# A transformer layer on eight cores: next chunk's input loaded in pieces, two result banks woven in the third feed-forward layer, Wo inside feed-forward groups, and adds in place

## The chip, the cores and the metric

The kernel runs on all eight cores of one Trainium2 chip. Each core has five engines that run instruction streams of their own and meet by semaphores: TensorE (PE in the rows; PEld is its weight load), VectorE (DVE), ScalarE (ACT), GpSimd (POOL) and SyncE (SP). POOL and SP issue all the DMA transfers here, each as a queue in order. The metric is the time in microseconds (us) of the slowest core, from launch to end.

## The reference

The input `x` is four sequences of 4096 tokens of 1024 values. With `xn = layernorm(x)` the result is `x + attention(xn) + ffn(xn)`:

```
q, k, v = xn @ Wq.T, xn @ Wk.T, xn @ Wv.T      # 32 half heads of 32 for q and k, 16 heads of 64 for v
aw      = softmax(q k / sqrt(32))              # two maps per head
attn    = (aw[0] - lam * aw[1]) @ v            # differential attention
attn    = rmsnorm(attn) * g * (1 - 0.8 + ...)  # per head, over 64 values
attention = attn @ Wo.T
h   = silu(xn w1 * s1) * (xn w2 * s2)          # 1024 -> 4096
h   = gelu(h h1 * s3);  h = gelu(h h2 * s4)    # 4096 -> 4096, twice
ffn = h w3 * s5                                # 4096 -> 1024
```

## The kernel before

Core `c` has sequence `c//2` and, of its queries, half `c%2`: 2048 own tokens, in four chunks of 512, and 4096 keys. There are three phases.

**Phase 1** (0 to 390 us) normalizes 32 tiles of 128 tokens and projects them in eight blocks of 512. One step of `ln_steps` (L305) loads tile j+3 (`ln_load`, SP), normalizes tile j+1 (VectorE, L282), takes the statistics of tile j+2 (VectorE, L271 to L273) and turns tile j (`ln_turn`: eight transposes on TensorE, L293, and a copy by ScalarE, L299). `proj_block` (L322) issues 24 groups of eight matmuls (L366) for own blocks, 16 for the others, and calls one step of `ln_steps` after every sixth or fourth group (L401). Its k and q groups need all four turned tiles of the block, a v group one of them. In block 0 the v groups come first.

**Phase 2** (390 to 850 us) runs the first feed-forward layer of the four chunks. The first stays in SBUF, the others go to the scratch `a_scr`.

**Phase 3** (850 to 4028 us) weaves two streams on TensorE. The attention has 1024 steps: scores (L792), exponentials on ScalarE (L809), values (L827), and sums on VectorE (L847, L851, L854). The filler is the generator `ffn` (L745). For each chunk it runs `h_stage` twice (32 groups of 32 matmuls, L602, each scaled by VectorE, L613), and `w3_stage` (L661): for two output halves `dh` and four token tiles `tt` a group of 32 matmuls (L675), times a scale (L687) plus a tile of `x` (L690), stored to the scratch `f_scr` (L693). When all the heads of a chunk are done, `wo_stage` (L704) multiplies them by Wo in eight groups of eight matmuls (L716), adds the tile from `f_scr` (L726) and stores to `out` (L731). It is run between two groups of the filler (`wo_maybe`, called at L637 and L699). Ahead of `w3_stage` SP issues the load of the next chunk's input from `a_scr` as one transfer of 4 MB (L752).

What sets the order: the loop at L958 counts the time of TensorE, ScalarE and VectorE with fixed costs (`now`, `adv`) and pumps filler matmuls up to a rate (`rate`, `AHEAD`, `BEHIND`). Filler groups alternate between two PSUM banks, `psF0` and `psF1` (`f_take`); the other bank is `aux_bank`. After each unit of 16 steps a finisher (`z`, `joined`, `square`, `ms`, `last`, L876 to L933) turns sums into the normalized head; its matmuls (L881, L914) go to the other bank inside a group of 32, at place 6 to 24 (`take_pending`, L937), and ScalarE reads that bank (L886, L917). Weights for the filler come in 1 MB slices through a ring of five buffers, issued by POOL (`fetch_w`, L188); a slice's buffer is free after its last matmul (`drop_w`). `xo` is a ring of four tiles for `x` and `f_scr`, `ft` one of two tiles for results. `x_loader` (L643) is two loads ahead.

## Time and profile before

| | |
|---|---|
| three runs | 4488.51, 4030.37, 4486.79 us (median 4486.79) |
| profiled execution | 4030.12 us; span 4028.6 us on the slowest core |
| spans of the eight cores | 3998.4 to 4028.6 us, granted TensorE clock 0.981 to 0.986 |
| TensorE matmuls | 3803.1 us busy, 94% of the span |
| VectorE | 2857.5 us, 71% |
| ScalarE | 2737.0 us, 68% |
| GpSimd | 171.9 us, 4% |

The busy time of TensorE holds slow stretches too: the same matmul takes longer where the granted clock is under 1.00. Length less busy time times granted clock is what a stretch lost to waits and to the clock together.

### The profile page before, as it was taken

What the parts mean: (1) busy time and instruction counts of PE and PEld (TensorE: products, weight loads), DVE (VectorE), ACT (ScalarE), POOL (GpSimd) and SP (SyncE); (2) the same over time, 40 slices, a digit from 0 to 9 for tenths busy, and PEclk for the clock granted to TensorE, in tenths of its full rate; (3) what the DMA queues carried; (4) which work ended last, traced back from release to release, by engine and by line L of the source; (5) the groups of instructions that cost most, each with busy time, mean ns of one, the idle gap of its engine ahead of it and who ended that gap; (6) DMA issues with size and microseconds to landing.
All of it is one profiled execution on the core that took longest, in us unless ns stands there. A gap on an engine that the chain in (4) does not pass through costs nothing.

```text
span 4028.6 us, 57527 instructions; the slowest of 8 cores (3998.4 to 4028.6 us)
## 1 busy us (share of the span) xinstructions
PE 3803.1 (94%) x21229; PEld 1512.4 (38%) x21634; DVE 2857.5 (71%) x2040; ACT 2737.0 (68%) x3055; POOL 171.9 (4%) x339
## 2 busy tenths in 40 slices
PE   6999999989999997899999988999999899999998
PEld 3444444433333332333333333333333333333333
DVE  3444111258888886888888877887888788788886
ACT  2222111158888886688888866888888778888884
POOL 0000000000000000000000000000000000000000
PEclk9999999999999998999999998999999999999999
DMA  7323533246666666866666668667766696666665
GB/s 169 105 95 93 116 70 66 67 92 128 129 129 125 122 131 151 175 128 123 130 123 132 131 149 175 121 126 130 132 134 125 164 188 124 127 128 119 128 136 128
DMA packets 141122, 509.83 MB, mean 127 GB/s; under 512 B 13712, under 2 KB 62864, under 8 KB 99888
## 3 DMA queue, kind: packets, MB, share of 16 engines
q0 software_dynamic: 45744, 333.60, 46.9%
q1 hardware_dynamic: 95104, 172.53, 14.0%
q8 instruction: 178, 2.92, 0.3%
q14 instruction: 96, 0.79, 0.1%
HBM read 789.19 MB, written 50.33 MB: 208 GB/s over the span
## 4 chain that ended last, share of the span: by engine, by line
PE 86%; DMA 7%; issue 2%; DVE 2%; ACT 2%; SPq 0%; DVEq 0%; ACTq 0%; POOLq 0%
PE psF L602 43%; PE psA L827 11%; PE pM L503 11%; PE psS L792 8%; PE ppj L366 7%; PE psF L675 4%; DMA xo<-f_scr 2%; DMA wb<-w3m 2%; DMA xo<-x 1%; DMA out<-ft 1%; ACT e L809 1%; DMA xt<-x 1%; DVE acc L854 1%; PE psF L716 1%; PE psF L881 1%
## 5 line engine op out<-in xcount | busy, mean ns | idle before, releaser
L809 ACT ACTIVATE e<-psS,biasb 128x512 bf16<-128x512 f32 (+2 forms) x2458 | 2229.5, 968 | 517.4 <-PE psS L792 451.0
L854 DVE TENSOR_TENSOR acc<-acc,e 128x2048 f32<-128x2048 f32 x832 | 1904.0, 2288 | 155.5 <-ACT e L809 115.9
L602 PE MATMUL psF<-bufY,wb 128*128 128x512 bf16 x3954 | 944.3, 380 | 22.8 <-issue 11.2
L602 PE MATMUL psF<-bufX,wb 128*128 128x512 bf16 x3950 | 943.9, 381 | 19.1 <-issue 10.8
L602 PEld LDWEIGHTS psF<-bufY,wb 128*128 128x128 bf16 x4096 | 365.1, 98 | 529.4 <-issue 152.2
L602 PEld LDWEIGHTS psF<-bufX,wb 128*128 128x128 bf16 x4096 | 365.2, 98 | 526.2 <-issue 149.0
L827 PE MATMUL psA<-e,vb 128*64 128x512 bf16 x4096 | 545.2, 388 | 2.6 <-DVE sA L837 2.6
L503 PE MATMUL pM<-xn_own,wb 128*128 128x512 bf16 x2007 | 442.7, 381 | 2.6 <-DVE lmt L427 0.4
L792 PE MATMUL psS<-qb,kb 32*128 32x512 bf16 x4096 | 407.4, 387 | 38.8 <-ACT e L809 33.9
L509 ACT ACTIVATE t0b<-pM,scl 128x1024 f32<-128x1024 f32 x64 | 71.2, 1113 | 363.7 <-PE pM L503 363.7
L613 DVE TENSOR_SCALAR gst<-psF,scl 128x512 f32<-128x512 f32 x256 | 191.0, 746 | 144.7 <-PE psF L602 143.2
L503 PEld LDWEIGHTS pM<-xn_own,wb 128*128 128x128 bf16 x2048 | 200.9, 98 | 244.0 <-issue 4.1
L792 PEld LDWEIGHTS psS<-qb,kb 32*128 32x128 bf16 x4096 | 104.4, 91 | 473.2 <-issue 473.2
L827 PEld LDWEIGHTS psA<-e,vb 128*64 128x64 bf16 x4096 | 189.5, 109 | 227.3 <-issue 123.9
L847 DVE TENSOR_TENSOR acc<-e 128x2048 f32<-128x2048 bf16 x64 | 146.5, 2290 | 46.7 <-ACT e L809 46.6
L521 DVE SCALAR_TENSOR_TENSOR astg<-pM,scl,t0b 128x1024 bf16<-128x1024 f32 x32 | 41.1, 1284 | 175.8 <-PE pM L503 175.8
L851 DVE TENSOR_TENSOR accb<-acc,e 128x2048 bf16<-128x2048 f32 x64 | 146.6, 2291 | 14.7 <-ACT e L809 10.4
L513 DVE SCALAR_TENSOR_TENSOR bufX<-pM,scl,t0b 128x512 bf16<-128x512 f32 x32 | 24.0, 751 | 183.0 <-PE pM L503 183.0
L383 DVE TENSOR_TENSOR sqb<-stg 128x512 bf16<-128x512 bf16 x96 | 40.9, 426 | 151.0 <-ACT stg L378 150.1
L675 PE MATMUL psF<-wb,bufX 128*128 128x512 bf16 x494 | 126.9, 398 | 17.1 <-DMA wb<-w3m 12.9
L675 PE MATMUL psF<-wb,bufY 128*128 128x512 bf16 x496 | 120.0, 384 | 16.0 <-DMA wb<-w3m 13.5
L190 POOL DMA_DIRECT2D wb<-h1m x128 | 67.6, 528 | 1439.2 <-PE psF L602 921.2
(99 smaller groups left out, 1761.7 us busy)
## 6 DMA issues: line engine op xcount, KB each, us to landing
wb<-h1m POOLq DMA_DIRECT2D x128, 1024.0 KB, 9.6
wb<-h2m POOLq DMA_DIRECT2D x128, 1024.0 KB, 9.2
kb<-k_scr SPq DMA_DIRECT2D x128, 256.0 KB, 8.3
vb<-v_scr SPq DMA_DIRECT2D x64, 512.0 KB, 6.8
wb<-w3m POOLq DMA_DIRECT2D x32, 1024.0 KB, 10.6
xt<-x SPq DMA_DIRECT2D x32, 512.0 KB, 6.9
wb<-w12m POOLq DMA_DIRECT2D x16, 1024.0 KB, 9.2
a_scr<-astg SPq DMA_DIRECT2D x32, 384.0 KB, 8.7
```

The source lines that it names most:

```text
L366: t_mm = pe.op(lambda e, lhs=lhs, rhs=rhs, ic=ic, pp=pp: e.matmul(pp, lhs, rhs, start=(ic == 0), stop=(ic == 7)), [*toks, *wt, *pfree] if ...
L503: tk = pe.op(lambda e, pp=pp, lhs=lhs, rhs=rhs, ic=ic, cc=cc: e.matmul(pp[:, 512 * cc:512 * (cc + 1)], lhs, rhs, start=(ic == 0), stop=(ic ...
L509: t_si = act.op(lambda e, pu=pu, hf=hf, ot=ot: e.activation(t0b[hf], pu, AF.Silu, scale=s1s[:, ot:ot + 1]), [t_u, t_scl, *t0_free[hf]])
L602: tk = pe.op(lambda e, pf=pf, wap=wap, ic=ic: e.matmul(pf, wap[:, 128 * ic:128 * (ic + 1)], src[:, 512 * ic:512 * (ic + 1)], start=(ic == ...
L613: t_e = dve.op(lambda e, slot=slot, pf=pf, ot=ot: e.tensor_scalar(gst[:, 512 * slot:512 * (slot + 1)], pf, ssc[:, ot:ot + 1], None, OP.mul ...
L675: tk = pe.op(lambda e, pf=pf, wsl=wsl, ic=ic, tt=tt: e.matmul(pf, src[:, 512 * ic + 128 * tt:512 * ic + 128 * (tt + 1)], wsl[1][:, 512 * ( ...
L792: tk = pe.op(lambda e, h=h, o=o: e.matmul(psS[:, o:o + 512], kb[32 * h:32 * (h + 1), 128 * kt:128 * (kt + 1)], qb[32 * h:32 * (h + 1), :], ...
L809: tk = act.op(lambda e, lo=lo, hi=hi, o=o: e.activation(ee[:, 512 * lo:512 * hi], psS[:, o:o + 512 * (hi - lo)], AF.Exp, bias=biasb[:, hd: ...
L827: tk = pe.op(lambda e, h=h, m=m, r=r, o=o: e.matmul(psA[64 * m:64 * (m + 1), :], vb[:, o:o + 64], ee[:, 512 * h:512 * (h + 1)], start=(kt ...
L847: tk = dve.op(lambda e: e.tensor_add(acc, eb[(i - 1) % 4], ee), [x_tok[i], acc_prev[0]])
L851: tk = dve.op(lambda e: e.tensor_add(accb, acc, ee), [x_tok[i], acc_prev[0], *accb_free[0]])
L854: tk = dve.op(lambda e: e.tensor_add(acc, acc, ee), [x_tok[i], acc_prev[0]])
```

## The change

- `wq` is loaded in two halves, and wq, wk and wv are split by output columns, not by rows; the v groups of block 0 run all four tiles of the first half, then of the second.
- In `proj_block` the step of `ln_steps` is called after group 3, 9, 15 and 21 of 24 (2, 6, 10 and 14 of 16, counted from 0) in place of after the last group of each quarter.
- The next chunk's input comes in eight loads of 512 KB (`load_piece`), four in each half of w3: one ahead of tile 0, one ahead of tile 1, two ahead of tiles 2 and 3. All wait for the last matmul of the second `h_stage`, as before.
- Tiles 2 and 3 of w3 are woven: both banks are taken, and the weight slices are used in turn by the one and the other tile.
- The adds write into the `xo` tile, which is stored; `ft` is one tile. An `xo` tile is free when its store has landed.
- A group of Wo is put whole into the other bank inside a filler group of 32, at place 2 to 20 (`take_wo`). The finisher's pieces may go to places 2 to 28, if the counted time of ScalarE leaves room before the group ends.
- At the end of a unit only `z` and `joined` are still forced out. For the last chunk Wo's first two loads are issued before the last two tiles of w3.

```diff
-        v_groups = [("v", tt, dh) for tt in range(4) for dh in range(2)]
+        v_groups = ([("v", tt, dh) for dh in range(2) for tt in range(4)] if b == 0 else
+                    [("v", tt, dh) for tt in range(4) for dh in range(2)])
...
                 emit_stat(*late.pop(0))
-            if n % every == every - 1:
+            if n % every == every // 2:
                 next(lns, None)
...
-    ft = Ring([S3(f"ft{i}", [128, 512], F32) for i in range(2)], sems("s_ft", 2))
-    s_x = sem("s_bx")
+    ft = Ring([S3("ft", [128, 512], F32)])
+    st_sems = sems("s_st", 4)
...
                 xi, xap, xfree = xo.take()
                 queue.append((xi, xap, sp.dma(lambda e: e.dma_start(xap, src), xo.sems[xi],
-                                              [*xfree, t])))
+                                              [*xfree, f_store.get(t)])))
...
-    def w3_stage(c, src, src_tok):
+    def w3_stage(c, src, src_tok, nxt, nxt_tok, nxt_free):
+        def load_piece():
+            if c + 1 < NQC:
+                k = len(nxt_tok) // 4
+                t = sp.dma(lambda e: e.dma_start(nxt[:, 2048 * k:2048 * (k + 1)],
+                                                 a_s[c][:, 2048 * k:2048 * (k + 1)]),
+                           s_x[k], [nxt_free])
+                nxt_tok.extend([t] * 4)
+
...
-                    wsl = ws[ic // 8]
+
+            def part(tt, b, s, ws):
+
+                for ic in range(8 * s, 8 * s + 8):
                     lastw = ic % 8 == 7 and (tt == 3 or ic == 31)
-                    tk = pe.op(lambda e, pf=pf, wsl=wsl, ic=ic, tt=tt: e.matmul(
-                        pf, src[:, 512 * ic + 128 * tt:512 * ic + 128 * (tt + 1)],
-                        wsl[1][:, 512 * (ic % 8):512 * (ic % 8 + 1)],
+                    tk = pe.op(lambda e, ic=ic: e.matmul(
+                        psF[b], src[:, 512 * ic + 128 * tt:512 * ic + 128 * (tt + 1)],
+                        ws[s][1][:, 512 * (ic % 8):512 * (ic % 8 + 1)],
                         start=(ic == 0), stop=(ic == 31)),
-                        [src_tok[ic], wsl[2], *(f_free[b] if ic == 0 else ())], mark=lastw)
-                    t_f = adv("pe", C_MM)
+                        [src_tok[ic], ws[s][2], *(f_free[b] if ic == 0 else ())], mark=lastw)
+                    adv("pe", C_MM)
                     if lastw and tt == 3:
-                        drop_w(wsl[0], tk)
+                        drop_w(ws[s][0], tk)
                     fstate["n"] += 1
                     if ic < 31:
                         yield
+                return tk
+
+            def store(tt, b, tk, dh):
+                r0 = 512 * c + 128 * tt
+                xi, xap, t_x = x_next()
                 ti, tap, tfree = ft.take()
-                t_a = dve.op(lambda e, tap=tap, pf=pf, dh=dh: e.tensor_mul(
-                    tap, pf, w3sb[:, 512 * dh:512 * (dh + 1)]), [tk, t_w3s, *tfree])
+                t_a = dve.op(lambda e: e.tensor_mul(
+                    tap, psF[b], w3sb[:, 512 * dh:512 * (dh + 1)]), [tk, t_w3s, *tfree])
                 f_free[b] = (t_a,)
-                t_b = dve.op(lambda e, tap=tap, xap=xap: e.tensor_add(tap, tap, xap), [t_a, t_x])
-                adv("dve", 2 * C_V512, t_f)
-                xo.free[xi] = (t_b,)
-                t_s = sp.dma(lambda e, tap=tap, r0=r0, dh=dh: e.dma_start(
-                    f_s[r0:r0 + 128, 512 * dh:512 * (dh + 1)], tap), ft.sems[ti], [t_b])
-                ft.free[ti] = (t_s,)
+                t_b = dve.op(lambda e: e.tensor_add(xap, tap, xap), [t_a, t_x])
+                f_ready[b] = adv("dve", 2 * C_V512, now["pe"])
+                ft.free[ti] = (t_b,)
+                t_s = sp.dma(lambda e: e.dma_start(
+                    f_s[r0:r0 + 128, 512 * dh:512 * (dh + 1)], xap), st_sems[xi], [t_b])
+                xo.free[xi] = (t_s,)
                 f_store[(c, tt, dh)] = t_s
+
+            for tt in range(2):
+                b = f_take(32)
...
+                load_piece()
+                for s in range(4):
+                    tk = yield from part(tt, b, s, ws)
+                store(tt, b, tk, dh)
                 yield
-                if tt == 3:
-                    yield from wo_maybe()
+
+            load_piece()
+            load_piece()
+            bs = {2: f_take(64), 3: f_take(64)}
+            if c == NQC - 1 and dh == 1:
+                last_wo.append(wo_stage(c))
+                next(last_wo[0])
+            for tt, s in ((2, 0), (3, 0), (2, 1), (3, 1), (2, 2), (2, 3), (3, 2), (3, 3)):
+                tk = yield from part(tt, bs[tt], s, ws)
+                if s == 3:
+                    store(tt, bs[tt], tk, dh)
+                    yield
         last_pe[0] = tk
...
     def wo_stage(c):
...
+        if c == NQC - 1:
+            yield
...
-                xi, xap, t_x = x_next()
-                b = f_take(8)
-                pf = psF[b]
+                b = aux_bank()
                 for g in range(NG):
-                    tk = pe.op(lambda e, pf=pf, wap=wap, g=g, tt=tt: e.matmul(
-                        pf, cat[:, QT * g + 128 * tt:QT * g + 128 * (tt + 1)],
+                    tk = pe.op(lambda e, b=b, wap=wap, g=g, tt=tt: e.matmul(
+                        psF[b], cat[:, QT * g + 128 * tt:QT * g + 128 * (tt + 1)],
                         wap[:, 512 * g:512 * (g + 1)], start=(g == 0), stop=(g == 7)),
                         [cat_tok[(c, g)], *((t_w, *f_free[b]) if g == 0 else ())],
                         mark=(g == 7))
-                    t_f = adv("pe", C_MM)
-                    fstate["n"] += 1
-                    if g < 7:
-                        yield
-                ti, tap, tfree = ft.take()
-                t_o = dve.op(lambda e, tap=tap, pf=pf, xap=xap: e.tensor_add(tap, pf, xap),
-                             [tk, t_x, *tfree])
-                adv("dve", C_V512, t_f)
+                    adv("pe", C_MM)
+                xi, xap, t_x = x_next()
+                t_o = dve.op(lambda e, b=b, xap=xap: e.tensor_add(xap, psF[b], xap), [tk, t_x])
+                f_ready[b] = adv("dve", C_V512, now["pe"])
                 f_free[b] = (t_o,)
-                xo.free[xi] = (t_o,)
-                t_s = sp.dma(lambda e, tap=tap, r0=r0, dh=dh: e.dma_start(
-                    out_d[r0:r0 + 128, 512 * dh:512 * (dh + 1)], tap), ft.sems[ti], [t_o])
-                ft.free[ti] = (t_s,)
+                t_s = sp.dma(lambda e, xap=xap, r0=r0, dh=dh: e.dma_start(
+                    out_d[r0:r0 + 128, 512 * dh:512 * (dh + 1)], xap), st_sems[xi], [t_o])
+                xo.free[xi] = (t_s,)
                 out_toks.append(t_s)
+                if tt == 3:
+                    drop_w(wi, tk)
+                    cat_free[0] = tk
                 yield
-            drop_w(wi, tk)
...
-            if c + 1 < NQC:
-                t_ld = sp.dma(lambda e, b=b, c=c: e.dma_start(b, a_s[c]), s_x, [last_pe[0]])
-                a1_tok = [t_ld] * 32
-            yield from w3_stage(c, a, a3_tok)
+            a1_tok = []
+            yield from w3_stage(c, a, a3_tok, b, a1_tok, last_pe[0])
...
         def last(t2):
+
+            while g == 0 and wo_due:
+                if not take_wo():
+                    pump(1)
             cp_done[0] = dve.op(lambda e: e.scalar_tensor_tensor(
                 cat[:, QT * g:QT * (g + 1)], cp, g128s, rB, OP.mult, OP.mult),
...
-        if pending and fstate["len"] == 32 and 6 <= fstate["n"] <= 24:
-            fn, ready, is_sum = pending[0]
-            if is_sum and not sums and not late and now["pe"] < ready + 20.0:
+        n = fstate["n"]
+        if pending and fstate["len"] == 32 and 2 <= n <= 28:
+            left = (32 - n) * 0.28
+            fn, ready, own = pending[0]
+            if fn.__name__ == "z" and not sums and not late and now["pe"] < ready + 20.0:
                 return False
-            if late or now["pe"] >= ready:
+            if late or (now["pe"] >= max(ready, f_ready[aux_bank()]) and
+                        max(now["act"] - now["pe"], 0.8) + 0.8 <= left):
                 pending.pop(0)
                 fn()
...
+
+    wo_run = [None]
+
+    def take_wo():
+
+        if wo_run[0] is None and wo_due and (wo_due[0], 3, 1) in f_store:
+            wo_run[0] = wo_stage(wo_due[0])
+        if wo_run[0] and fstate["len"] == 32 and 2 <= fstate["n"] <= 20 and (
+                now["pe"] >= f_ready[aux_bank()]):
+            if next(wo_run[0], "end") == "end":
+                wo_run[0] = None
+                wo_due.pop(0)
+                return 0
+            return 8
+        return 0
 
     n_fill = NQC * (1024 + 1024 + 256) + (NQC - 1) * 64
...
-                while pending:
-                    if not take_pending(late=True):
-                        emitted += pump(1)
+
+            while i % NST == NST - 1 and any(own for fn, ready, own in pending):
+                if not take_pending(late=True):
+                    emitted += pump(1)
             emit_add(i)
...
                 spaced = 3
+            got = take_wo()
+            if got:
+                emitted += got
+                continue
             if not pump(1):
...
-    for _ in wo_maybe():
-        pass
+    for b in last_wo[0]:
+        fstate["cur"] ^= 1
```

On SyncE, at the start of the first chunk's w3, `bufY` is the next chunk's input, `xo` the tiles of x, `f_scr` the stored results, `kb`, `qb` and `vb` the attention's inputs. Before:

```order
L752 DMA bufY<-a_scr 128x16384
L651 DMA xo<-x 128x512 x3
L693 DMA f_scr<-ft 128x512
L651 DMA xo<-x 128x512
L693 DMA f_scr<-ft 128x512
L651 DMA xo<-x 128x512
L693 DMA f_scr<-ft 128x512
```

With the change:

```order
L653 DMA xo<-x 128x512 x2
L667 DMA bufY<-a_scr 128x2048
L653 DMA xo<-x 128x512
L705 DMA f_scr<-xo 128x512
L667 DMA bufY<-a_scr 128x2048
L653 DMA xo<-x 128x512
L705 DMA f_scr<-xo 128x512
L667 DMA bufY<-a_scr 128x2048 x2
L653 DMA xo<-x 128x512
L705 DMA f_scr<-xo 128x512
```

The first two tiles of x are now issued ahead of any piece, and each later one behind a piece or two of 512 KB instead of behind the 4 MB.

On TensorE, the end of the first half of w3 in the first chunk (`psF0`, `psF1` are the result banks, `wb` the weight slices; attention's rows are left out). Before, tile 3 runs through its four slices at once, and then the second half begins in wb3:

```order
L675 MATMUL psF1<-wb4,bufX 128x512 x7
L675 MATMUL psF1<-wb0,bufX 128x512 x3
...
L675 MATMUL psF1<-wb0,bufX 128x512 x5
...
L675 MATMUL psF1<-wb1,bufX 128x512 x8
L675 MATMUL psF1<-wb2,bufX 128x512 x2
...
L675 MATMUL psF1<-wb2,bufX 128x512 x5
```

With the change, from tile 2's part with wb0 on:

```order
L682 MATMUL psF0<-wb0,bufX 128x512 x5
L682 MATMUL psF1<-wb0,bufX 128x512 x5
...
L682 MATMUL psF1<-wb0,bufX 128x512 x3
L682 MATMUL psF0<-wb1,bufX 128x512 x2
...
L682 MATMUL psF0<-wb1,bufX 128x512 x6
L682 MATMUL psF0<-wb2,bufX 128x512 x4
...
L682 MATMUL psF1<-wb1,bufX 128x512 x7
L682 MATMUL psF1<-wb2,bufX 128x512 x3
...
L682 MATMUL psF1<-wb2,bufX 128x512 x5
L682 MATMUL psF0<-wb3,bufX 128x512 x8
```

After the last matmul with wb0, 32 w3 matmuls now follow in the same half, where before 16 did; wb4 is free after its eighth matmul with tile 3, 48 w3 matmuls (24 before) from the half's end.

On TensorE, the first Wo stage (`cat` holds the finished heads; attention's rows are left out). Before:

```order
L602 MATMUL psF1<-bufY,wb0 128x512
L716 MATMUL psF0<-wb1,cat 128x512 x7
...
L716 MATMUL psF0<-wb1,cat 128x512
L716 MATMUL psF1<-wb1,cat 128x512 x8
L716 MATMUL psF0<-wb1,cat 128x512
...
L716 MATMUL psF0<-wb1,cat 128x512 x7
L716 MATMUL psF1<-wb1,cat 128x512
...
L716 MATMUL psF1<-wb1,cat 128x512 x7
L716 MATMUL psF0<-wb2,cat 128x512 x3
```

With the change:

```order
L747 MATMUL psF0<-wb1,cat 128x512 x8
...
L605 MATMUL psF1<-bufY,wb0 128x512 x10
...
L605 MATMUL psF1<-bufY,wb0 128x512 x8
...
L605 MATMUL psF1<-bufY,wb0 128x512
L605 MATMUL psF0<-bufY,wb2 128x512 x9
...
L747 MATMUL psF1<-wb1,cat 128x512 x8
...
L605 MATMUL psF0<-bufY,wb2 128x512 x4
L747 MATMUL psF1<-wb1,cat 128x512 x8
```

The eight groups stood in one row; now matmuls of the next chunk's first `h_stage` and of the attention stand between most of them.

## Rows read from the trace of the kernel before

A row of the windows view has start:end, the length, then busy us with the number of instructions of PE, PEld, DVE, ACT and POOL, then the granted TensorE clock, the DMA share and GB/s.

**Rows 1.** Windows view, a steady stretch and the first transition

```profile
2600.00:2700.00 100.00, 98.83 (x592) 37.70 (x598) 87.73 (x54) 85.84 (x94) 5.28 (x10) 1.00 0.67 124
1510.00:1700.00 190.00, 156.13 (x861) 57.15 (x876) 137.13 (x94) 122.75 (x138) 7.38 (x14) 0.90 0.75 165
```

**Rows 2.** Windows view, the ten stretches in which TensorE loses time in phase 3

```profile
1520.00:1550.00 30.00, 16.32 (x83) 5.63 (x84) 12.91 (x11) 12.45 (x15) 0.00 (x0) 0.72 0.61 204
1570.00:1600.00 30.00, 22.03 (x109) 7.28 (x111) 19.72 (x15) 15.43 (x19) 0.20 (x1) 0.83 1.00 193
1670.00:1700.00 30.00, 19.10 (x92) 6.46 (x92) 14.64 (x13) 12.20 (x14) 0.53 (x1) 0.83 0.90 231
2340.00:2350.00 10.00, 4.07 (x14) 1.32 (x15) 7.62 (x5) 3.98 (x4) 0.00 (x0) 0.66 0.40 140
2370.00:2400.00 30.00, 20.50 (x111) 7.07 (x113) 23.11 (x17) 16.17 (x18) 0.53 (x1) 0.89 0.96 196
2470.00:2510.00 40.00, 23.33 (x113) 7.76 (x111) 19.82 (x15) 14.39 (x16) 1.06 (x2) 0.74 0.65 174
3130.00:3150.00 20.00, 17.57 (x88) 6.64 (x87) 6.86 (x6) 14.55 (x16) 0.00 (x0) 0.91 0.88 296
3160.00:3200.00 40.00, 31.57 (x173) 11.18 (x177) 34.25 (x23) 26.35 (x31) 2.18 (x4) 0.91 0.86 180
3270.00:3300.00 30.00, 24.55 (x128) 8.55 (x130) 20.93 (x17) 15.53 (x18) 1.06 (x2) 0.89 0.75 183
3960.00:3980.00 20.00, 13.29 (x79) 4.70 (x80) 15.36 (x10) 11.35 (x13) 0.00 (x0) 1.00 0.88 195
```

**Rows 3.** Timeline, VectorE's add of x in the first transition (start, length, wait)

```profile
1537.09 0.69 DVE L690 TENSOR_TENSOR ft<-ft,xo 128x512 f32<-128x512 f32 x1 [16.47 <-DMA xo<-x]
```

**Rows 4.** DMA issues of the whole program (count, KB each, median us to landing)

```profile
wb<-w3m POOLq DMA_DIRECT2D x32, 1024.0 KB, 10.6
...
xt<-x SPq DMA_DIRECT2D x32, 512.0 KB, 6.9
...
bufY<-a_scr SPq DMA_DIRECT2D x2, 4096.0 KB, 20.5
```

**Rows 5.** DMA issues between 1620 and 1680 us, loads of partial results for Wo

```profile
xo<-f_scr SPq DMA_DIRECT2D x5, 256.0 KB, 39.4
```

**Rows 6.** Timeline, VectorE's add in the first Wo stage

```profile
1693.53 0.69 DVE L726 TENSOR_TENSOR ft<-psF,xo 128x512 f32<-128x512 f32 x1 [8.32 <-DMA out<-ft]
```

**Rows 7.** Lines view, projections of phase 1 (busy, mean ns, idle before by releaser)

```profile
L366 PE MATMUL ppj<-xn_own,wb 128*128 128x512 bf16 x251 | 65.6, 412 | 11.7 <-ACT xn_own L299 11.4
...
L366 PE MATMUL ppj<-xoth,wb 128*128 128x512 bf16 x250 | 65.1, 409 | 13.3 <-ACT xoth L299 12.0 <-DVE kmx L348 0.9 <-issue 0.2
```

**Rows 8.** Timeline of TensorE, a steady stretch and two block ends of phase 1

```profile
50.90 5.34 PE L366 MATMUL ppj<-xn_own,wb 128*128 128x512 bf16 x24
...
137.52 0.61 PE L293 MATMUL ptr<-identb,xnb 128*128 128x128 bf16 x8
...
142.55 8.26 PE L366 MATMUL ppj<-xn_own,wb 128*128 128x512 bf16 x24 [3.99 <-ACT xn_own L299]
...
196.70 6.80 PE L366 MATMUL ppj<-xn_own,wb 128*128 128x512 bf16 x23 [3.99 <-ACT xn_own L299]
```

**Rows 9.** Waits of TensorE, 900 to 3990 us: sum, number, longest, in us

```profile
PE psF L602 <- ACT rA L917: 9.3, 3, 3.7
```

**Rows 10.** Timeline of the start: ScalarE's fourth copy and TensorE's next group

```profile
41.73 1.01 ACT L299 ACTIVATE xn_own<-ptr 128x1024 bf16<-128x1024 bf16 x1
...
41.87 5.30 PE L366 MATMUL ppj<-wb,xn_own 128*128 128x512 bf16 x16 [4.42 <-DVE stg L373]
```

**Rows 11.** Timeline of VectorE at the end of phase 3

```profile
3989.96 0.75 DVE L896 SCALAR_TENSOR_TENSOR sA<-sA,lamv,rB 128x512 f32<-128x512 f32 x1 [1.78 <-ACT rB L889]
...
3995.12 0.75 DVE L926 SCALAR_TENSOR_TENSOR cat<-cp,g128sc,rB 128x512 bf16<-128x512 f32 x1 [2.30 <-ACT rB L920]
...
4011.06 1.31 DVE L726 TENSOR_TENSOR ft<-psF,xo 128x512 f32<-128x512 f32 x2 [5.94 <-DMA xo<-f_scr]
```

49 lines of the change are left out of this document (20 added, 29 removed).

## The prediction, on record before the changed kernel ran

> **What bounds the kernel now.** I read the cores first: spans of 3998.4 to 4028.6 us at nearly one clock, so one core stands for all. The busy shares name TensorE (94%), and the windows view says how far. In a steady stretch its matmuls fill 98.83 of 100 us at clock 1.00: 1.2 us per 100 us is lost, and nothing else can be won there [rows 1]. Time is to be had only where TensorE stands still or runs at a lower clock. For a stretch I take its loss as length less busy time times clock. The ten stretches of phase 3 in which this is large lie where one chunk goes over to the next [rows 2]. Their releasers sort them into three kinds.
>
> - **x late.** 1520, 2340 and 3130: 18.2 + 7.3 + 4.0 = 29.5 us in 60 us. VectorE's add waits 16.47 us for a tile of x [rows 3]. That tile's load stands in SP's queue behind the 4 MB load, whose like takes 20.5 us to land [rows 4]. The sums of the attention queue behind this add, then ScalarE, then TensorE. Less the steady loss: 28.8 us.
> - **w3's slices late.** 1570, 2370, 3160 and 3960: 11.7 + 11.8 + 11.3 + 6.7 = 41.5 us in 120 us, net 40.1 us. Here TensorE waits for the second half's slices, which can only be issued as the first half's buffers come free. The DMA share reads 1.00, 0.96, 0.86 and 0.88 in these stretches [rows 2].
> - **Wo.** 1670, 2470 and 3270: 14.1 + 22.7 + 8.2 = 45.0 us in 100 us, net 43.8 us. Eight adds stand 8 matmuls apart, each with a load and a store: the loads take 39.4 us to land [rows 5], and an add waits 8.32 us for the store of a result tile [rows 6].
>
> In phase 1 the projections idle 11.4 + 12.0 us for ScalarE's copies [rows 7]. At 3.99 us each [rows 8] that is six block ends. The matmuls behind them are slow: 24 in 8.26 us, 23 in 6.80, against 5.34 for 24 [rows 8], so 2.9 and 1.7 too much, 2.3 in the mean.
>
> **The change part by part.**
>
> *x in front of pieces.* The first two tiles of x go ahead of all pieces, the later ones behind one piece or two of 512 KB. A 512 KB load lands in 6.9 us [rows 4], and a tile is asked for two w3 groups ahead. I leave 1 us per transition: 28.8 − 3 = **25.8**. Bounds of what is left: 0, and 3 × 6.9 = 20.7.
>
> *Eight loads for one.* Eight loads end to end at 6.9 us are 55 us, against 20.5 for one [rows 4]. They have the whole of w3 to land in: 256 w3 matmuls, with as much attention beside them, are over 43 us at 592 per 100 us [rows 1], and even the last two have 64 w3 matmuls before the next chunk begins. Cost 0; above it stands rival 5.
>
> *Two tiles woven.* The first and second buffers come free 48 and 32 w3 matmuls before the half's end, instead of 24 and 16; the third has no more room than before. A slice lands in 10.6 us [rows 4]; the third still has 32 w3 matmuls, with attention about 60, or 10.1 us [rows 1]. I leave 2 us for each of four chunks: 40.1 − 8 = **32.1**. Bounds of what is left: 0, and all 40.1 if the transfers as such are the limit.
>
> *Wo among other groups.* Eight adds now spread over some 200 matmuls. A Wo result must leave its bank before that bank's next use, and its tile is free only when its store has landed, but there are four tiles for the two result tiles of before. I leave 3 us for each of three stages: 43.8 − 9 = **34.8**, bounds of what is left 0 and 43.8.
>
> *Turns earlier.* From the turn (start 137.52) to the next matmul (142.55) is 5.03 us, of which the turn itself is 0.61 [rows 8]. Behind the last turn there now are two groups in blocks of 24 (16 matmuls, 3.56 us at the 5.34 rate), or one in blocks of 16 (1.78). Left: 5.03 − 0.61 − 3.56 = 0.9 at four ends, 2.6 at two, 8.7 in all. I take it that no slow matmuls follow gaps this short. Before: 6 × 3.9 + 6 × 2.3 = 37.2; so **28.5**. Bounds: 20 (slow matmuls stay at two ends, and the copies come a few us later than I think) to 37.
>
> *Finisher.* TensorE waits 9.3 us for ScalarE to read the other bank, three times [rows 9]. The room check keeps those pieces out of groups that end too soon: **9**, bounds 0 and 9.3.
>
> *Start.* The first copies run one group sooner behind fewer matmuls. ScalarE's fourth copy ends at 42.74, and TensorE resumes at 41.87 after a wait of 4.42 [rows 10] that x sets and not the weights; so splitting those by halves buys nothing, and one group less is done by then. Cost **3.5**, bounds 2.6 and 4.3.
>
> *Tail.* The last finisher takes 5.91 us, from 3989.96 to the end of the row at 3995.12. It ran under w3 matmuls; later TensorE and VectorE waited 5.94 us for the last tiles from `f_scr` [rows 11]. Now the last two tiles count as one group of 64, into which no finisher goes, so the chain comes into the open; but Wo's first loads are issued ahead of those tiles. About 6 against about 6: **0**, bounds −4 and +4.
>
> *Adds in place.* The add of x wrote over one of its inputs before too, in 0.69 us [rows 3], and Wo's, which did not, took 0.69 as well [rows 6]: **0**.
>
> Sum: 25.8 + 32.1 + 34.8 + 28.5 + 9 − 3.5 = 126.7. The profiled execution took 4030.12 us, so **3903 us**. That is against an execution like the profiled one, which agrees with the lowest of the three runs shown (4030.37) and lies 10.2% under their median (4486.79). Two per cent is about what a measurement of this kernel can tell from no change: under 3949.5 is faster, over 4110.7 slower.
>
> **The rivals.**
>
> 1. *The DMA engines become the bound in the transitions.* From 1510 to 1700 they moved 0.75 × 190 = 142.5 us of full work [rows 1]. Without its 44 us of losses (18.2 + 11.7 + 14.1) the stretch is 146 us, a share of 0.98. For: share 1.00 beside the wait for slices. Against: the pieces spread, and POOL's slices are not held by SP's queue. Then w3's gain is given back: 3903 + 32 = 3935. Chance 0.15.
> 2. *Wo's wait stays*, since a tile of `xo` now waits for a store to land where before only `ft` did. For: 8.32 us of wait for a store [rows 6]. Against: four tiles, and more matmuls between. 3903 + 35 = 3938. Chance 0.08.
> 3. *The turns do not help*: TensorE waits at the block ends for something that is as late as before, such as VectorE's normalization, whose order is unchanged. 3903 + 28.5 = 3932. Chance 0.07.
> 4. *Slower: Wo's loads become a chain.* Load k+2 is issued behind the store of k−1 on SP, which waits for the add of k−1; so from Wo's first add to its seventh two loads must land in a row. At 39.4 us [rows 5] that is 78.8 us, while the 223 matmuls that stand there take 37.7. The stall of 41 us sits on VectorE in front of the attention's sums. With 6 us of low clock behind it (as in 2470 to 2510: 23.33 × 0.26) it is 47 us, three times 141, against the 9 that I left: 3903 + 132 = 4035. It costs from 19 us per load, and eats the whole gain from 39. For: the 39.4 of that stretch. Against: Wo now runs within h1, where the DMA share is as in the steady 0.67 [rows 1]. Chance 0.04.
> 5. *Eight small loads cost more than one.* If nothing overlaps, 8 × 6.9 − 20.5 = 34.7 us more per transition [rows 4], 104 in all: 3903 + 104 = 4007. It decides only if the pieces land one after the other and the last of them after w3's end. For: per byte 6.9 us for 512 KB is 2.7 times 20.5 for 4 MB. Against: the 43 us and more above. Chance 0.03.
> The Trainium skill ("DMA: Bandwidth & Descriptors", "Measured (HBM→SBUF, 128 partitions, SWDGE, issued from GpSimd)") has this rule, and it speaks against the change: batch transfers to 1 MiB or more. By the fit under "Anatomy of one DMA — SWDGE (gpsimd) path" of that page (2.0 us plus the bytes over 436 GB/s) seven more loads are an estimated 14 us of fixed time per transition, 42 in all, and with that on the path the sum would be 3945. The rows agree in direction; no run here shows a 512 KB load of this scratch.
>
> **The numbers.** My forecast has 0.63, with a range of its own of 3870 (no leftover at all) to 3930. The range of 3870 to 3955 takes in the first three rivals, and the first with half of Wo's gain lost (3935 + 17 = 3952). Faster by over 2%: the forecast and rivals 1 to 3 are 0.93, less 0.07 for pairs of these rivals together, **0.86**; within 2%: the pairs and most of rivals 4 and 5, **0.12**; slower by over 2%, rivals 4 and 5 at once: **0.02**.
>
> **What would show it.** In the changed profile no wait of VectorE's add for x over 3 us; TensorE's clock at 1.00 through w3; its wait for w3's slices under 3 us a chunk, and for Wo's adds gone; at block ends waits under 1 us (own blocks) and under 3 us (others) with no slow matmuls behind; no waits for ScalarE's reads of `rA`; in the tail one wait of about 6 us in front of Wo. I am wrong if the DMA share stands at 1.00 beside a wait for slices (rival 1), if VectorE waits for `f_scr` in h1 (2 or 4), if h1 waits for its input (5), or if a block end waits 4 us (3).

## The result and the profile after

The changed kernel took 3924.83 us in the median of four runs (3923.99 to 4317.60), the kernel before 4259.27 (4030.37 to 4488.51). Either kernel has some executions in which the cores of one die run at a lower clock and longer; the ratio leaves these out: **0.9736, 95% interval 0.9708 to 0.9764**. The profiled execution took 3924.15 us, 106 us less than that of before; 127 were forecast (3903 us).

The page of the changed kernel, the lines that the first table answers to:

```profile
span 3922.6 us, 57926 instructions; the slowest of 8 cores (3903.0 to 3922.6 us)
PE 3819.5 (97%) x21634; PEld 1508.0 (38%) x21634; DVE 2854.9 (73%) x2040; ACT 2736.1 (70%) x3055; POOL 172.2 (4%) x340
```

Its windows, columns as in [rows 1]: a steady stretch, the first transition, and three of the stretches in which TensorE still loses time (`...` marks lines left out).

```profile
2500.00:2600.00 100.00, 99.97 (x605) 37.70 (x602) 87.36 (x54) 87.33 (x95) 5.28 (x10) 1.00 0.67 132
1490.00:1680.00 190.00, 179.58 (x1047) 66.68 (x1044) 161.75 (x109) 142.98 (x163) 8.97 (x17) 0.97 0.85 180
1530.00:1550.00 20.00, 16.92 (x89) 5.43 (x88) 16.98 (x15) 11.85 (x14) 0.00 (x0) 0.83 1.02 202
...
3080.00:3100.00 20.00, 15.77 (x88) 5.53 (x89) 14.87 (x9) 12.39 (x15) 0.00 (x0) 0.91 0.99 228
3160.00:3180.00 20.00, 14.92 (x83) 5.15 (x83) 11.19 (x9) 11.96 (x16) 0.53 (x1) 0.91 0.64 168
```

The first transition has matmuls in 179.58 of 190 us, where it had 156.13 at clock 0.90 [rows 1]. Two of the three stretches shown have a DMA share of 1.0; the third, in a Wo stage, has 0.64. The steady stretch also corrects a reading of mine: its matmuls fill 99.97 us, where I read 98.83 [rows 1]. The 1.2 us per 100 that I took for a steady loss were records missing from the trace that I read. It is that of core 0, which has 21229 matmul records for 21634 on most other cores, and core 1 of the same execution, with all of its records, fills the same stretch:

```profile
2600.00:2700.00 100.00, 99.98 (x597) 37.85 (x595) 87.72 (x54) 84.74 (x93) 5.28 (x10) 1.00 0.66 124
```

What TensorE waited for after phase 2 (sum, times, longest):

```profile
PE psS L812 <- ACT e L829: 16.3, 3, 14.8
PE psF L682 <- DMA wb<-w3m: 9.5, 3, 4.2
PE psF L747 <- DVE xo L754: 7.7, 2, 4.6
PE psF L935 <- DVE csq L929: 5.5, 2, 4.7
PE psF L901 <- DVE xo L754: 5.1, 1, 5.1
PE psF L682 <- DVE ft L699: 4.3, 4, 1.1
```

The 14.8 us are the start of the attention, where the kernel before waits 13.3. The waits for ScalarE's reads of `rA` [rows 9] are gone but for 1.3 us. VectorE waited for x 5.1 us in all (4.6 the longest), where a single wait was 16.47 [rows 3]. New are waits of w3 for a bank (L699; they come with the weave, tile by tile they are 0.1 us). The wait for the last finisher (L929) has grown to 4.7 us.

To set this beside the terms of the prediction I take the time between the first matmuls of the stages, as the mean of all eight cores of a profile. The end of TensorE's work came at 4008.3 us before and 3909.3 after. That is 99 us; the slowest core gained 7 more since the cores lie closer together. A second profile of the changed kernel, taken with other experiments, gave every stage within 1.0 us, so these lengths are the measure for the experiments.

| part | before | after | won | forecast |
|---|---|---|---|---|
| phase 1 | 389.6 | 366.7 | 22.9 | 28.5 − 3.5 = 25 |
| w3, chunks 0 to 2 | 110.0, 100.4, 96.6 | 91.1, 88.5, 90.7 | 36.7 | 25.8 + 27.6 = 53.4 |
| w3, chunk 3 | 84.4 | 85.4 | −1.0 | 4.5 |
| h1 with Wo, three | 364.5, 368.8, 362.1 | 353.1, 354.5, 356.5 | 31.3 | 34.8 |
| the other h1 and h2, phase 2 | 2111.0 | 2106.2 | 4.8 | 9 |
| last Wo | 20.8 | 16.5 | 4.3 | 0 |
| sum | | | 99.0 | 126.7 |

(The slices' 32.1 are split into the first three chunks and the last.) Most of the missing 28 us is in w3.

### The profile page after: what moved, and what is told of

It is laid out like the page before. It is cut to its first block, busy times and chain, and to the rows that moved or that the text cites. A ratio compares the mean times of both kernels' runs of the same rounds, so it can differ in the third digit from the quotient of the medians.

```text
span 3922.6 us, 57926 instructions; the slowest of 8 cores (3903.0 to 3922.6 us)
## 1 busy us (share of the span) xinstructions
PE 3819.5 (97%) x21634; PEld 1508.0 (38%) x21634; DVE 2854.9 (73%) x2040; ACT 2736.1 (70%) x3055; POOL 172.2 (4%) x340
## 3 DMA queue, kind: packets, MB, share of 16 engines
q1 hardware_dynamic: 98128, 172.53, 14.9%
## 4 chain that ended last, share of the span: by engine, by line
PE 91%; DMA 4%; DVE 2%; issue 1%; ACT 1%; SPq 0%; DVEq 0%; ACTq 0%; POOLq 0%
PE psF L605 47%; PE psA L847 12%; PE pM L504 11%; PE psS L812 8%; PE ppj L367 6%; PE psF L682 4%; DMA xo<-x 1%; DMA xt<-x 1%; PE psF L747 1%; DVE acc L874 1%; DMA xo<-f_scr 1%; PE psF L901 1%; ACT e L829 1%; PE pstat L344 0%; DMA wb<-w3m 0%
## 5 line engine op out<-in xcount | busy, mean ns | idle before, releaser
L874 DVE TENSOR_TENSOR acc<-acc,e 128x2048 f32<-128x2048 f32 x832 | 1904.3, 2289 | 131.5 <-ACT e L829 91.4
L605 PE MATMUL psF<-bufX,wb 128*128 128x512 bf16 x4096 | 966.2, 381 | 0.0
L605 PE MATMUL psF<-bufY,wb 128*128 128x512 bf16 x4096 | 966.0, 381 | 0.0
L812 PE MATMUL psS<-qb,kb 32*128 32x512 bf16 x4096 | 405.9, 386 | 17.0 <-ACT e L829 16.3
## 6 DMA issues: line engine op xcount, KB each, us to landing
wb<-w3m POOLq DMA_DIRECT2D x32, 1024.0 KB, 10.3
a_scr<-astg SPq DMA_DIRECT2D x32, 384.0 KB, 10.5
```

The costliest lines, as they stand in the source:

```text
L605: tk = pe.op(lambda e, pf=pf, wap=wap, ic=ic: e.matmul(pf, wap[:, 128 * ic:128 * (ic + 1)], src[:, 512 * ic:512 * (ic + 1)], start=(ic == ...
L812: tk = pe.op(lambda e, h=h, o=o: e.matmul(psS[:, o:o + 512], kb[32 * h:32 * (h + 1), 128 * kt:128 * (kt + 1)], qb[32 * h:32 * (h + 1), :], ...
L874: tk = dve.op(lambda e: e.tensor_add(acc, acc, ee), [x_tok[i], acc_prev[0]])
```

## The experiments

Each kernel is the changed one with one edit, or with two where it says so; of the edits the lines that count are shown, with the kernel's name behind them, and `...` for the rest. "Later" and "sooner" compare the mean end of TensorE's work with 3911 us, the mean of the two profiles of the changed kernel; ratios are to the kernel before.

**The changed kernel again.**

> The changed kernel once more, as the measure for the three runs beside it. By the profile at hand, mean of the eight cores: phase 1 366.7 us, the four w3 stages 91.1, 88.5, 90.7 and 85.4 us, the end of TensorE's work at 3909 us; the ratio to the kernel before stays near 0.974.

Ratio 0.9729 (0.9702 to 0.9757); phase 1 367.0, w3 91.4, 89.5, 90.9, 85.1, end 3912.5.

**x and the load of the next chunk.** First one load of 4 MB ahead of x, then one load of 4 MB behind the first two loads of x:

```diff
+                t = sp.dma(lambda e: e.dma_start(nxt, a_s[c]), s_x[0], [nxt_free])   # both
+        load_piece()                                                                # the first only
         x_next = x_loader([(x_d[512 * c + 128 * tt:512 * c + 128 * (tt + 1),
```

> The changed kernel with the next chunk's input as one load of 4 MB ahead of the loads of x again. Theory A, the prediction's term: x comes late in three transitions and 26 us come back, 3951, with one wait of VectorE's add of over 10 us per transition. Rival: the eight pieces cost something themselves, since they lie beside the second half's slices (the last of which took 13.1 us to land, 10.3 in the mean); with the load done early the slices come sooner, up to 6 us a transition, and the net is 8, 3933.

> The changed kernel with the next chunk's input as one load of 4 MB, but behind the first two loads of x. Theory A, the place behind x is what counts: the third tile of x still queues behind 20.5 us of transfer, but is asked for two groups (about 22 us) ahead, so x is late by a few us at most: 3930. Theory B, the size counts: the 4 MB fill the DMA engines while the first half's slices and x are due, so half of the 39 us that the load ahead of x costs come back: 3945.

Ahead of x: 0.9815 (0.9790 to 0.9839), 38 us later, w3 106.8, 99.4, 101.5. Behind two tiles of x: 0.9725 (0.9710 to 0.9741), end 3910.4, the same as with eight pieces. VectorE's waits for x, the first kernel and then the second:

```profile
DVE xo L700 <- DMA xo<-x: 41.3, 3, 16.6
```

```profile
DVE xo L699 <- DMA xo<-x: 6.3, 2, 5.6
```

The place does all of it, the size nothing. The term of 25.8 was if anything small, when all else is as changed; the price of eight small loads (rival 5) is not seen.

**Weaving tiles 2 and 3.** Tile by tile, each with a group of 32; and in the woven loop, but straight:

```diff
-            for tt, s in ((2, 0), (3, 0), (2, 1), (3, 1), (2, 2), (2, 3), (3, 2), (3, 3)):
+            for tt in (2, 3):                    # w3_by_tile
+                b = f_take(32)
...
+            for tt, s in ((2, 0), (2, 1), (2, 2), (2, 3), (3, 0), (3, 1), (3, 2), (3, 3)):   # w3_straight
```

> The changed kernel with tile 2 of w3 run through all its slices ahead of tile 3, as before; both banks are still taken. Theory A, the prediction's term: the waits for slices come back, 32 us more, 3957. Theory B, that this term was too large: the changed kernel's w3 stages still have 8.7 us each over the steady rate (91.0 against 82.3), and the kernel before had 11 to 14 each beside the waits for x, so weaving is worth 3 x 4 = 12 us and this gives 3937. Rival C: the slices are late because the DMA engines are full, whatever the order: 3925 to 3930.

> The changed kernel with tiles 2 and 3 of w3 as two groups of 32 that take one bank each, as before; the pieces stay. Lengths are means of eight cores between the first matmuls of the stages. Theory A, the prediction's term: 32 us come back, of them 8 in each of the first three w3 stages (91 to 99 us) and the rest in Wo behind them. Rival B: in w3_straight most of the loss came from holding both banks through 64 matmuls (its last stage was 92.7 us, before 84.4 without any weaving), so here the last stage is 85 and the others 94, 10 us in all.

Straight: 0.9789 (0.9766 to 0.9813), 30 us later. By tile: 0.9810 (0.9781 to 0.9838), 33 us later: w3 97.1, 97.3, 96.6, 89.7, and the Wo stages behind them 8 us in all. Waits for slices were 35.2 us in the slowest core, against 9.5:

```profile
PE psF L682 <- DMA wb<-w3m: 35.2, 12, 6.3
```

Rival C (the order does not matter) is out, and so is rival B: holding both banks costs 3 us at most (the last stage, 92.7 straight against 89.7). Weaving is worth what the term said, when x is in time.

**What is left in w3.** Four runs: the third buffer free sooner, less traffic (the rest of the next chunk's input is left out), both, and a sixth buffer (with the staging tile `gst` in bf16 to make room).

```diff
+            for tt, s in ((2, 0), (3, 0), (2, 1), (3, 1), (2, 2), (3, 2), (2, 3), (3, 3)):   # w3_full_weave
+                t = sp.dma(lambda e: e.dma_start(nxt[:, 2048 * k:2048 * k + 128],            # thin_pieces
+    wbuf = [A(f"wb{i}", [128, 4096], BF16) for i in range(6)]                               # ring6
...
```

> The changed kernel with w3's last four parts in the order (2,2)(3,2)(2,3)(3,3) in place of (2,2)(2,3)(3,2)(3,3): the third buffer comes free 40 w3 matmuls before its successor is used, not 32. Theory A, that this buffer comes free too late: the waits for slices (3 us a chunk) and the slow clock behind them go, w3 stages of chunks 0 to 2 lose 5 us each, 3910. Rival B, the DMA engines are full there: the slice is asked for sooner and lands no sooner, 3925. Rival C: the results of tiles 2 and 3 now end 8 matmuls apart and the next half waits for their banks, 2 us more for each of eight halves, 3940.

> The changed kernel with each of the eight pieces cut to 128 of its 2048 columns; the rest of the next chunk's input is left out, the order of all instructions is the same. Theory B, full DMA engines: the last slice lands in 10 us instead of 13, the waits for slices in chunks 0 to 2 go, 5 us for each and the slow clock with them, w3 stages near 85, 3908. Theory A, the buffer comes free too late: at 10.3 us for a slice the wait falls from 3 to about 1 us, w3 stages near 88, 3916. If neither holds, 3925.

> Pieces cut to 128 of 2048 columns (the rest of the next chunk's input is left out) and the third buffer free 40 w3 matmuls ahead, both at once. Theory two limits: each alone left the last slice where it was, landing at 1539; together it is issued near 1523.7 and lands 11 us later, at 1535, the wait goes under 1 us and w3 stages of chunks 0 to 2 are 86. Rival: what holds the slice is neither, but the attention's loads of k and v and the h1 slice beside it: stages stay 89 to 90.

> The changed kernel with six weight buffers; the feed-forward staging tile is bf16 to make room, so results differ by rounding. Theory two limits: the last slice is late because three slices of 8.6 us must follow the first freed buffer (issued 1513, needed 1536), and neither an earlier buffer for the last nor less traffic alone helps. With a sixth buffer one slice more is issued ahead, in the stretch 1500 to 1510 where the DMA share is 0.37; all slices land in time, w3 stages of chunks 0 to 2 fall from 91.4, 89.5, 90.9 to 84, 3905. Rival: the DMA engines are full over the whole transition, and the h1 slices come late in their place: 3920.

In the changed kernel POOL issues three slices of the second half as buffers come free, and TensorE waits for the third:

```profile
1512.97 0.53 POOL L190 DMA_DIRECT2D wb<-w3m  x1 [24.69 <-PE psF L682]
1518.27 0.53 POOL L190 DMA_DIRECT2D wb<-w3m  x1 [4.78 <-PE psF L682]
1525.74 0.53 POOL L190 DMA_DIRECT2D wb<-w3m  x1 [6.94 <-PE psF L682]
...
1538.89 0.58 PE L682 MATMUL psF<-wb,bufX 128*128 128x512 bf16 x1 [3.08 <-DMA wb<-w3m]
```

From the first issue to the third landing are 25.9 us, 8.6 for each slice, and a slice of the last chunk, where no input is loaded, takes about as long by itself (issues between 3800 and 3818 us). In the first transition (1500 to 1545 us) each of the three takes 13.0 in the median, since they overlap:

```profile
wb<-w3m POOLq DMA_DIRECT2D x2, 1024.0 KB, 8.4
...
wb<-w3m POOLq DMA_DIRECT2D x3, 1024.0 KB, 13.0
```

So it is the row that counts. In the mean of the cores and of the first three chunks the three need 26.8 us from the first issue, and TensorE comes to the third after 24: 72 w3 matmuls and as many of the attention. When the slices are asked for matters little: tile by tile (w3_by_tile, above) all three are issued within 7 us instead of 14, and the row takes 25.9. With the third buffer free 2 us sooner it takes 25.9 too. On core 1 the slice was issued at 1523.67 and the wait stayed:

```profile
1539.58 0.59 PE L682 MATMUL psF<-wb,bufX 128*128 128x512 bf16 x1 [3.67 <-DMA wb<-w3m]
```

On other cores it went; over all, the wait for slices in the first three chunks fell from 8.8 to 6.2 us. With less traffic the row takes 26.3, with both edits 24.5.

Ratios: full weave 0.9723 (0.9707 to 0.9740), thin pieces 0.9719 (0.9702 to 0.9736), both 0.9713 (0.9685 to 0.9741), sixth buffer 0.9749 (0.9725 to 0.9773; its phase 1 is 377.6 us, 11 more, the reason is open, and the rest 3 sooner). What each leaves in the first three w3 stages together, mean of the cores (idle time in front of TensorE by releaser, and its busy time times one less the granted clock while it is busy):

| kernel | w3 stages | idle | of it slices | of it banks | low clock |
|---|---|---|---|---|---|
| before | 110.0, 100.4, 96.6 | 44.0 | 16.5 | 1.7 | 13.6 |
| changed | 91.1, 88.5, 90.7 | 14.9 | 8.8 | 4.1 | 5.5 |
| changed, second profile | 91.4, 89.5, 90.9 | 15.6 | 10.5 | 3.4 | 6.2 |
| w3_by_tile | 97.1, 97.3, 96.6 | 27.6 | 26.1 | 0.1 | 10.8 |
| w3_full_weave | 89.5, 88.6, 89.6 | 14.1 | 6.2 | 5.3 | 3.4 |
| thin_pieces | 90.1, 88.0, 89.0 | 13.0 | 7.2 | 4.4 | 4.0 |
| thin_full_weave | 89.8, 87.7, 89.1 | 13.1 | 2.7 | 7.8 | 3.4 |
| ring6 | 89.6, 88.4, 90.2 | 14.0 | 0.0 | 9.0 | 4.6 |

Theory "two limits" holds for the slices: each edit alone leaves most of the wait (6.2 and 7.2 of 8.8 us), both together leave 2.7, a sixth buffer none. It fails for the time: w3 was to be 84 to 86 and stays at 88 to 90, because the wait for banks takes its place. In the kernel with six buffers a tile of x is late beside the additional slice, VectorE stands, and works off 12 us of the attention's sums before it empties the bank:

```profile
1509.14 0.69 DVE L702 TENSOR_TENSOR xo<-ft,xo 128x512 f32<-128x512 f32 x1 [4.97 <-DMA xo<-x]
1509.75 11.87 DVE L874 TENSOR_TENSOR acc<-acc,e 128x2048 f32<-128x2048 f32 x5
1521.54 0.68 DVE L699 TENSOR_TENSOR ft<-psF,w3bc 128x512 f32<-128x512 f32 x1
```

TensorE then waits 4.36 us for that row (L699). In the full weave, where the results of tiles 2 and 3 come 8 matmuls apart, the banks cost 5.3 us in place of 3.4 to 4.1.

**Wo.** Between groups again, and this with the adds in two tiles of their own; the adds alone.

```diff
+                b = aux_bank() if c == NQC - 1 else f_take(8)     # wo_between, wo_between_ft
+                yield from wo_maybe()                              # both, at the places of before
...
+    ft = Ring([S3(f"ft{i}", [128, 512], F32) for i in range(2)], sems("s_ft", 2))   # wo_between_ft, add_in_ft
```

> The changed kernel with the first three Wo stages run between groups of the filler again, eight groups of eight matmuls in a row; adds stay in place. Theory A, the prediction's term: 35 us come back, 3960. Rival: Wo's loads and stores were late before because of the 4 MB load and the two result tiles, and both are gone: 15 us or less, 3940.

> The changed kernel with Wo between groups and the adds into two tiles of their own, both undone together. Theory A: what the Wo stages won is these two together, so the three Wo stages (353, 355, 357 as changed; 359, 365, 358 with Wo between groups alone) go back to 364, 369, 362 as before, 31 us more than the changed kernel, 3955. Rival: the rest was won because no 4 MB load and no late slices run into Wo's time any more: the stages stay at 359, 365, 358, 3943.

> The changed kernel with the adds into two tiles of their own again, which are stored; a tile of x or f_scr is free after the add. Theory A, the prediction: 0, within 3 us. Rival: of the 31 us that the three Wo stages lost (mean of the cores), running them between groups gave back only 17; the other 14 are the result tiles, so Wo stages of 353, 355 and 357 become 4 to 5 us longer each, 3938.

Between groups: 0.9766 (0.9744 to 0.9788), 16 us later, Wo stages 359.0, 365.2, 357.6. With two result tiles as well: 0.9788 (0.9772 to 0.9804), 23 us later, 359.4, 366.0, 356.8, and w3 5 us longer. These are the stages that the rival had named; theory A's 31 us are not reached. In the three Wo stages (mean of the cores) TensorE waits for Wo's adds 26.3 us before, 26.1 between groups, 25.8 with result tiles as well, and 10.4 as changed. So the place between other matmuls takes 16 us. The adds in place take none there: VectorE's wait for the store of a result tile becomes one for a tile from `f_scr`, whose load now stands behind the store of that tile. The first kernel, then the second:

```profile
DVE xo L762 <- DMA xo<-f_scr: 35.6, 7, 10.0
```

```profile
DVE ft L763 <- DMA out<-ft: 36.4, 7, 12.6
```

The adds alone: 0.9803, unclear by its interval (0.9723 to 0.9883). In its profile the granted clock is 0.975 to 0.984 on cores 0 to 3 and 0.990 to 0.993 on cores 4 to 7, so I compare the latter: the end is 8 us later than in the two profiles of the changed kernel, which lie 5 us apart there, and the Wo stages are 2.0, 2.4 and 0.0 us longer than in the second profile. My 0 for the adds in place was too small by a few us; the runs do not size it better. What is missing of the 31 us is the finisher.

**The finisher's rule** as before:

```diff
-        if pending and fstate["len"] == 32 and 2 <= n <= 28:
+        if pending and fstate["len"] == 32 and 6 <= n <= 24:
-            if late or (now["pe"] >= max(ready, f_ready[aux_bank()]) and
-                        max(now["act"] - now["pe"], 0.8) + 0.8 <= left):
+            if late or now["pe"] >= ready:
```

> The changed kernel with the finisher's pieces placed as before (places 6 to 24, as soon as their time has come, without the room check). Theory A, the prediction's term: 9 us come back, with three waits of up to 3.7 us of TensorE for ScalarE's read of rA in the second feed-forward layer of chunks 0 and 1, whose stages of 328.7 and 329.1 us become 333.5 and 331.9 as before. Rival: these waits came from the place of the finisher against the woven order as a whole, and stay away: within 2 us.

There is no ratio for it; the profiled execution, the one that can be compared, took 3939.67 us, and its end is 15 us later. The second layers take 333.7 and 331.9 us as before, and its waits are those of [rows 9]:

```profile
PE psF L605 <- ACT rA L938: 9.2, 3, 3.7
```

But the Wo stages are longer too, 358.5, 358.8, 356.4, so the rule is worth about 8 us in the second layers and 9 in the stages that I had put down to Wo. Only one of the three waits shown stands in a second layer; the other two, 3.0 and 3.7 us, stand in Wo stages, as 3.11 and 3.7 did before. All the waits for reads of that bank after phase 2 are 16.2 us before (mean of the cores), 8.9 of them in Wo stages, and I had counted the 9.3 of [rows 9].

**The turns.** After the last group again, in all blocks or in block 0 alone; one group earlier in blocks of 16; and the best of these.

```diff
-            if n % every == every // 2:
+            if n % every == every - 1:                                       # turns_last
+            if n % every == (every - 1 if b == 0 else every // 2):           # turns_last_block0
+            if n % every == (every // 2 if every == 6 else 1):               # turns_two_left
+            if n in ((5, 11, 17, 21) if b == 0 else (3, 9, 15, 21) if b < 4 else (1, 5, 9, 13)):   # turns_best
```

> The changed kernel with one thing undone: in all blocks of phase 1 the step that turns a tile is called after the last group of each quarter again. Theory A, the prediction's own terms: the block ends give back 28.5 us and the start wins 3.5, so 25 us more than the changed kernel, 3950 us, with six waits of about 4 us for ScalarE's copies and slow matmuls behind them. Rival: the turns did nothing, and phase 1 is shorter because its weights come in halves by output columns: 3925, and phase 2 still begins near 368 us.

> The changed kernel with the old place of the turns in block 0 alone. Theory A, the prediction's term for the start: 3.5 us less in phase 1, 363 us, if what block 0's end gains is small. Rival: block 0's end gives back its 4 us wait and 2 us of slow matmuls, so phase 1 is 369 us; the start's term was then too large or the end of block 0 is worth more than it.

> The changed kernel with the turns in blocks of 16 groups one group earlier (after groups 1, 5, 9 and 13), so that two groups stand behind the last one there too. Theory A: the two waits of 2.3 us at the ends of these blocks (267 and 303 us) go to under 1, and the slow matmuls behind them (24 in 7.0 us where 5.34 is the full rate) with them: 2 x (1.9 + 1.7) = 7 us, phase 1 360 us in place of 367, the whole 3918. Rival: an earlier turn waits for the normalization of its tile, and the wait only moves: 367.

> The changed kernel with each block's turns where the runs so far put them: in block 0 after groups 5, 11, 17 and 21, in the other own blocks as changed, in the blocks of 16 groups after 1, 5, 9 and 13. Theory: phase 1 was 366.9 us as changed and 362.2 with the last rule alone; the old place of the turns in block 0 cost 3.6 us more in all, of which its end costs about 6, so the start is worth 2.7 and phase 1 is 359.5 us, 7 us less than the changed kernel, 3917. Rival: with the first three turns of block 0 later, the last one waits for its copy as the others did, and phase 1 stays at 362.

| kernel | phase 1 | ratio (interval) |
|---|---|---|
| changed | 366.7, 367.0 | 0.9736, 0.9729 |
| turns_last | 391.9 | 0.9781 (0.9758 to 0.9803) |
| turns_last_block0 | 370.6 | 0.9735 (0.9716 to 0.9754) |
| turns_two_left | 362.2 | 0.9717 (0.9701 to 0.9732) |
| turns_best | 361.5 | 0.9710 (0.9696 to 0.9725) |

turns_last gives back 25.0 us in phase 1, by six waits at the block ends (from 60 us on):

```profile
PE ppj L367 <- ACT xoth L300: 12.0, 3, 4.0
PE ppj L367 <- ACT xn_own L300: 11.4, 3, 4.0
```

That this is the 28.5 − 3.5 of the prediction is luck, for the start gives nothing back. The first group that needs all four turned tiles begins at 48.7 us before (mean of the cores) and at 52.5 as changed, and at 53.1 in turns_last and 53.2 in turns_last_block0, which both have the old place of the turns there. So the start did lose some 4 us, but to the split of the weights or the new order of the v groups, and the block ends alone are worth 25.0. In the whole of phase 1 turns_last is 2.3 us behind the kernel before. Block 0 alone gives back 3.7, at its end, as the rival had it. In the start of the changed kernel TensorE waits twice, 7.2 us, where it waited 4.42 [rows 10]:

```profile
31.70 1.89 PE L367 MATMUL ppj<-wb,xn_own 128*128 128x512 bf16 x8 [0.65 <-ACT xn_own L300]
40.13 3.28 PE L367 MATMUL ppj<-wb,xn_own 128*128 128x512 bf16 x8 [6.55 <-ACT xn_own L300]
```

In the changed kernel the ends of the blocks of 16 groups read

```profile
267.17 7.03 PE L367 MATMUL ppj<-xoth,wb 128*128 128x512 bf16 x24 [2.27 <-ACT xoth L300]
302.52 6.95 PE L367 MATMUL ppj<-xoth,wb 128*128 128x512 bf16 x24 [2.27 <-ACT xoth L300]
```

a wait of 2.27 (2.6 was forecast), but with slow matmuls behind it, 1.7 us more than the 5.34 of [rows 8], which I had ruled out (granted clock 0.79 from 267 to 275 us). With one group more behind the turn, the same place reads

```profile
265.81 3.40 PE L367 MATMUL ppj<-xoth,wb 128*128 128x512 bf16 x15 [0.75 <-DVE stg L374]
```

and phase 1 is 4.6 us shorter. The old start with the new end (turns_best) wins another 0.7, not 2.7. These two are the fastest versions of the whole computation that were run, 5 to 6 us under the changed kernel in the mean of the cores; the intervals of the ratios overlap, and the two can't be told apart.

## Why the prediction missed by a sixth

The direction and the places were as forecast, and the time, 3925, lies in the forecast's own range. The gain was sized too large: 106 us on the slowest core, 127 forecast. Of the signs named ahead, the waits for copies at block ends and for h1's input came as said; VectorE's wait for x (4.6 us), the slices (up to 4.2 us), the clock in w3 (0.83 from 1530 to 1550 us), the waits for Wo's adds and the slow matmuls behind waits at block ends did not. By its steps:

- **x in front of pieces, two tiles woven: 57.9 forecast, 35.7 won. This step failed**, in the words "I leave 1 us per transition", "the third still has 32 w3 matmuls", "I leave 2 us for each of four chunks". In the first three chunks 9 us were to be left; 20.4 were (slices 8.8, banks 4.1, other waits 2.0, low clock 5.5). For the slices I set one slice's time against the time ahead of that slice, but the three overlap, and their row takes 26.8 us in the 24 that they have, beside all other loads. The banks, and the low clock behind waits of 2 to 4 us, I had at nothing without a reason. What the kernel before lost there was sized too large as well, 62.2 us in the sum: by the table it is 57.6. Length less busy time times the mean clock counts the low clock of idle time too. The two errors, 11.4 and 4.6, make up the 16.7 us that are missing in these chunks, within 1 us. In the last chunk 4.5 us were forecast and 1.0 lost: the slices gave 4.2 (5.1 to 0.9), but the last finisher costs 4.7 where it cost 2.1, and a wait for VectorE's sums 1.9.
- **Rival 1** (full DMA engines, all of w3's gain given back, 3935) is half true: the share is 1.0 where TensorE waits, but it is one row of slices, not the transition. The weave still saves 26 − 9 us of waits for them. Less traffic alone takes 2 to 3 us off the waits.
- **Eight loads**: 0 and 0 (one_load). The place behind x carries the term, and rival 5 is out. The Trainium skill, weighed there ("DMA: Bandwidth & Descriptors"), has the rule of 1 MiB or more per transfer (under "Measured (HBM→SBUF, 128 partitions, SWDGE, issued from GpSimd)"). The estimate of 42 us by its fit (under "Anatomy of one DMA — SWDGE (gpsimd) path") was for the case that the fixed times are on the path; one_load shows that they were not. Both are for transfers that GpSimd issues, and these are issued by SP.
- **Wo**: 34.8 and 31.3; on the slowest core 12.8 us of waits for its adds are left in three pieces of up to 5.1, where 9 were put. The first of them:

```profile
1639.86 0.69 DVE L754 TENSOR_TENSOR xo<-psF,xo 128x512 f32<-128x512 f32 x1 [5.62 <-DMA xo<-f_scr]
...
1640.70 3.42 PE L747 MATMUL psF<-wb,cat 128*128 128x512 bf16 x8 [4.56 <-DVE xo L754]
```

  The cause was in part another: of the 31, the place between other matmuls gives 16 and the finisher's rule 9, and the four tiles in place of two 0.4 (Wo between groups) to 4.4 (the adds alone); the rest is not told apart. The sign named for rivals 2 and 4 is there in small: VectorE waits 16.3 us for `f_scr` in these stages, up to 6.3. Their prices, 35 and 132 us, are out. The loads of the first stage (1620 to 1680 us) land in 10.3 us, where it was 39.4 [rows 5]:

```profile
xo<-f_scr SPq DMA_DIRECT2D x5, 256.0 KB, 10.3
```

- **Finisher**: 9 forecast, 7.6 won in the two second layers where it works (4.8 with the other stages), 9 more in Wo's. The mechanism held, and the term was too small: it counted 9.3 us of 16.2.
- **Turns and start**: 25 and 22.9. The turns alone are worth 25.0 where 28.5 were forecast, and rival 3 is out. The start lost about 4 us, near the 3.5, but not by the turns; the split of the weights and the new order of the v groups were not run apart. Slow matmuls stayed behind waits of 2.3 us.
- **Tail**: 0 and 4.3 in Wo. The finisher stands in the open as forecast, between w3 and Wo, where it costs 4.65 us:

```profile
3900.34 0.59 PE L935 MATMUL psF<-csq,halves 128*128 128x512 bf16 x1 [4.65 <-DVE csq L929]
```

The undone parts sum to more than the whole (26 + 33 + 38 + 23 + 15 = 135 against 99), so losses cover each other. Two such places are seen. Tile by tile, the Wo stages too are 8 us longer. And slices cost 26.1 us tile by tile with x in time, by chunk 8.1, 9.4 and 8.6, but 16.5 in the kernel before (7.8, 5.2, 3.5). That TensorE stood still for x meanwhile does not explain this, for it stood longest in the first transition, where the slices cost the same; the cause is open. Terms read from separate stretches of one trace add up only if what is late next has time left, and in w3 it had not.
